# An expert stage with three up-projection buffers, TensorE turning two pairs ahead and doing down two pairs behind, and one PSUM bank for the down result

## The chip, the cores and the metric

The kernel runs on one core of a Trainium2 chip. The metric is the device time of one execution in microseconds; the median of the runs is compared, less is better. The engines are named as the profile names them: PE is TensorE (PEld its weight loads), DVE is VectorE, ACT is ScalarE, POOL is GpSimd, SP is SyncE.

## What is computed

The input is x with 16 sequences of 256 tokens and 128 features. A time-mixing block and a gated feed-forward block come first; they fill the first part of the kernel and the change leaves them as they are. The second part is a mixture of experts with eight experts, two per token:

```python
scores = einsum('btd,ed->bte', x, gate_w)
topk_scores, topk_idx = top_k(scores, 2)
topk_probs = softmax(topk_scores)
h12 = einsum('btd,ehd->bteh', x, w12)          # H = 256
h1, h2 = h12[..., :H], h12[..., H:]
hidden = silu(h1) * h2
expert_out = einsum('bteh,edh->bted', hidden, w3)
y = sum(total_probs[..., None] * expert_out, axis=-2)
```

Here x is the normalised output of the first part; y is added to it.

## The kernel before

Each engine has its own program, written by hand; semaphores named S["..."] order them (`after(eng, name, n)` waits until the semaphore has counted n).

The first part works through 8 chunks of 512 tokens. Its last steps choose two experts for every token and scatter each token's row to its experts' regions in DRAM (`rows_d`, 130 words a row: 128 features, a label that tells where the result goes, and a weight).

The expert stage then works on 72 slots of 128 rows, all of one expert each, two slots at a time: 36 pairs. For pair q:

- SP loads both slots' rows into `xg[q % 6]`, two DMAs (L284 to L296). There are BUFS = 6 such buffers. The load waits for `yo_ready` of pair q-6 (L294).
- PE turns the rows (`turn_rows`, L786 to L790) into `p_tr`; ACT copies that to `xgT` (`turned_rows`, L605).
- ACT copies the two experts' up weights to `w_up` (`expert_weights`, L612).
- PE does the up projection (`up`, L792 to L801), 8 matmuls of 128x128 (two records each in the trace), into `p_up`, which has two banks a pair.
- ACT takes tanh of the gate half (`th`, L599), DVE makes `gate_h` = (th + 1) * gate half and `hid` = gate_h * other half (L1052 to L1061).
- PE does the down projection (`down`, L803 to L814), 4 matmuls, into `p_r` for even and `p_f` for odd pairs. It waits for hid of q and for yo of q-2.
- DVE weighs the result (`weigh`, L1063 to L1073): a copy of the label from xg to `result_row`, and two multiplications by the weight that stands in xg, to `yo[q % 6]`. The second signals `yo_ready`.
- POOL scatters yo to `res_d` by the labels, two indirect DMAs (L436 to L443).

What order each engine takes is set by `rounds` (L217): an engine's steps are listed with a lag, and in round i it does each step for pair i minus its lag. PE has turn_rows with lag -1, up with 0, down with 1; ACT has turned_rows with -1, tanh with 0, the next weights with -2; DVE has gate_hidden with 0, weigh with 1. So in round i, PE turns pair i+1, does up of i and down of i-1, and DVE does gate_h and hid of i and weigh of i-1. An engine runs its list strictly in order, so a step that waits holds up all that stand behind it. Rounds 6 on run as a loop over six pairs; those at both ends are written out.

After the stage SP reads the results back (`o_all`), DVE and POOL add them to x_all, and ACT stores the output.

Of the kernel before, what the change touches and what calls it, by code (L numbers as in the profile page):

```python
# [5 lines left out]
F32 = mybir.dt.float32  # L6
# [3 lines left out]
ACT = mybir.ActivationFunctionType  # L10

B, L, D = 16, 256, 128
P = 128
# [3 lines left out]
CT = TPC * P  # L17
# [4 lines left out]
E, H = 8, 256  # L22
# [17 lines left out]
PAIRS = SLOTS // 2  # L40
BUFS = 6
EARLY = 3
NOWHERE = 2 * RESULTS


def build(nc, x_in, w_in, v_in, experts_in, out):
    ctx = ExitStack()
    with ctx:
        def sb(name, shape, dt=F32):
            return ctx.enter_context(nc.sbuf_tensor(name, shape, dt))  # L50

        def bank(name):
            return ctx.enter_context(nc.psum_tensor(name, [P, CT], F32))
# [60 lines left out]
        pair_slot = sb("pair_slot", [P, BUFS, PAIRS // BUFS]); used = sb("used", [P, TOPK, BUFS, PAIRS // BUFS])  # L114
        pair_end = sb("pair_end", [P, EARLY]); is_late = sb("is_late", [P, EARLY])
        late_wait = sb("late_wait", [P, EARLY], I32)
        rounds_used = sb("rounds_used", [P, TOPK, BUFS]); last_scatter = sb("last_scatter", [P, TOPK, BUFS], I32)

        w_exp = sb("w_exp", [P, E * EW])
        xg = [sb(f"xg{n}", [P, 2, ROW]) for n in range(BUFS)]  # L120
        xgT = [sb(f"xgT{n}", [P, 2, P]) for n in range(2)]
        w_up = [sb(f"w_up{n}", [P, 2, 2 * H]) for n in range(2)]
        th = sb("th", [P, 2, H]); gate_h = sb("gate_h", [P, 2, H])
        hid = [sb(f"hid{n}", [P, 2, H // P, P]) for n in range(2)]
        yo = [sb(f"yo{n}", [P, 2, D]) for n in range(BUFS)]
        result_row = [sb(f"result_row{n}", [P, 2], U32) for n in range(BUFS)]
        o_all = sb("o_all", [P, TOPK, TILES, D])
# [6 lines left out]

        p_up = [ctx.enter_context(nc.psum_tensor(f"p_up{n}", [P, 2, CT], F32)) for n in range(2)]
        p_h = [p_up[0][:, 0, :], p_up[0][:, 1, :]]; p_k = p_up[1][:, 0, :]; p_v = p_up[1][:, 1, :]
        p_tr = bank("p_tr"); p_r = bank("p_r"); p_tok = bank("p_tok"); p_f = bank("p_f")

        names = """x_first x_second x_rest weights_in vecs_in zeroed ident_ready halves ew_ready ew2_ready decay_ready
        ln1_stats ln1_moments ln1_var ln1_rstd z1_ready nm1_ready nm2_ready y1_ready z1_T xn_ready  # L140
# [14 lines left out]
        S = {n: sem(n) for n in names}  # L155
# [16 lines left out]
        def after(eng, name, count):  # L172

            if isinstance(count, int) and count <= 0:
                return
            eng.wait_ge(S[name], count)
# [40 lines left out]
        def rounds(eng, steps, first_round):  # L217

            lags = [lag for _, lag in steps]
            last_round = (PAIRS - 1 + min(lags) - (BUFS - 1)) // BUFS

            def turn(r, u):
                for step, lag in steps:
                    if not isinstance(r, int) or 0 <= r * BUFS + u - lag < PAIRS:
                        off, place = divmod(u - lag, BUFS)
                        step(r * BUFS + (u - lag), r + off, place)

            for i in range(min(lags), first_round * BUFS):  # L230
                turn(i // BUFS, i % BUFS)
            with eng.Fori(first_round, last_round + 1) as r:
                for u in range(BUFS):
                    turn(r, u)
            for i in range((last_round + 1) * BUFS, PAIRS + max(lags)):
                turn(i // BUFS, i % BUFS)
# [16 lines left out]
        def _(sp):  # L253
# [24 lines left out]
            sp.wait_ge(S["late_wait_ready"], 1)  # L278
            late = [sp.value_load(late_wait[0:1, q:q + 1], min_val=1, max_val=2) for q in range(EARLY)]

# [3 lines left out]
            def load(q, r, u):  # L284

                first_row = first_rows(q)
                if isinstance(q, int) and q < EARLY:

                    sp.wait_ge(S["late_rows"], late[q])
                elif isinstance(q, int) and q == EARLY:  # L290

# [19 lines left out]
        def _(pool):  # L311
# [12 lines left out]
            pool.wait_ge(S["pads"], 1)  # L324
            pool.memset(pad[:, D:D + 1].bitcast(I32), NOWHERE).then_inc(S["pads"], 1)
            pool.memset(ones_e[:, :], 1.0).then_inc(S["consts"], 1)
# [8 lines left out]
                .then_inc(S["consts"], 1)  # L335
            pool.iota(pair_end[:, :], pattern=[[2 * P, EARLY]], base=2 * P, **small).then_inc(S["consts"], 1)
            pool.iota(token_no[:, :], pattern=[[1, TILES]], base=0, channel_multiplier=TILES,
# [118 lines left out]
        def _(act):  # L456
# [142 lines left out]
            def tanh(q, _, u):  # L599

                after(act, "up_done", q + 1)
                after(act, "gate_h_ready", q)
                act.activation(th[:, :, :], p_up[u % 2][:, :, 0:H], ACT.Tanh, scale=0.5).then_inc(S["tanh_ready"], 1)  # L603

            def turned_rows(q, _, u):  # L605

                after(act, "xg_T", q + 1)
                after(act, "up_done", q - 1)
                act.activation(xgT[u % 2][:, :, :], p_tr[:, 0:2 * P].rearrange("p (n m) -> p n m", n=2), ACT.Copy)\
                    .then_inc(S["xgT_ready"], 1)  # L610

            def expert_weights(q, _, u):  # L612


                act.load(loaded, slot_w[0:1, bass.ds(q * 2, 2)])
                for n in range(2):
                    first_col = act.snap(loaded[n], min_val=0, max_val=(E - 1) * EW)
                    act.activation(w_up[u % 2][:, n, :], w_exp[:, bass.ds(first_col, 2 * H)], ACT.Copy)  # L618

            def next_expert_weights(q, r, u):  # L620
                if not isinstance(q, int) or q >= 2:
                    expert_weights(q, r, u)


            for q in range(2):
                expert_weights(q, 0, q)
            rounds(act, [(turned_rows, -1), (tanh, 0), (next_expert_weights, -2)], 1)

            for c in range(CHUNKS):
                act.wait_ge(S["higher_added"], c + 1)  # L630
# [4 lines left out]
        def _(pe):  # L635
# [156 lines left out]
            def up(q, _, u):  # L792

                after(pe, "xgT_ready", q + 1)
                for n in range(2):
                    for h in range(2 * H // P):
                        mm = pe.matmul(p_up[u % 2][:, n, h * P:(h + 1) * P], w_up[u % 2][:, n, h * P:(h + 1) * P],  # L799
                                       xgT[u % 2][:, n, :], start=True, stop=True)  # L800
                mm.then_inc(S["up_done"], 1)  # L801

            def down(q, _, u):  # L803

                pe.load(loaded, slot_w[0:1, bass.ds(q * 2, 2)])
                first_col = [pe.snap(value, min_val=0, max_val=(E - 1) * EW) for value in loaded]
                after(pe, "hid_ready", q + 1)
                after(pe, "yo_ready", q - 1)
                for n in range(2):
                    for j in range(2):  # L810
                        mm = pe.matmul((p_r, p_f)[u % 2][:, n * D:(n + 1) * D], hid[u % 2][:, n, j, :],  # L811
                                       w_exp[:, bass.ds(first_col[n] + (2 * H + j * D), D)],
                                       start=(j == 0), stop=(j == 1))
                mm.then_inc(S["down_done"], 1)  # L814

            rounds(pe, [(turn_rows, -1), (up, 0), (down, 1)], 1)

        @block.vector
        def _(dve):
# [224 lines left out]
            for k in range(TOPK):  # L1044
                tiles_until = cum[:, E - TOPK + k:E - TOPK + k + 1]
                last = dve.tensor_scalar(used[:, k, :, :], pair_slot[:, :, :], tiles_until, None, ALU.is_lt)
# [5 lines left out]
            def gate_hidden(q, _, u):  # L1052

                after(dve, "tanh_ready", q + 1)
                after(dve, "hid_ready", q)
                dve.scalar_tensor_tensor(out=gate_h[:, :, :], in0=th[:, :, :], scalar=1.0, in1=p_up[u % 2][:, :, 0:H],  # L1056
                                         op0=ALU.add, op1=ALU.mult).then_inc(S["gate_h_ready"], 1)
                after(dve, "gate_h_ready", q + 1)
                after(dve, "down_done", q - 1)
                dve.tensor_tensor(hid[u % 2][:, :, :, :].rearrange("p n j m -> p n (j m)"), gate_h[:, :, :],  # L1060
                                  p_up[u % 2][:, :, H:2 * H], ALU.mult).then_inc(S["hid_ready"], 1)  # L1061

            def weigh(q, r, u):  # L1063

                after(dve, "down_done", q + 1)
                after(dve, f"scattered{u}", r * 32)
                dve.tensor_copy(result_row[u][:, :].rearrange("p (n o) -> p n o", o=1),
                                xg[u][:, :, D:D + 1].bitcast(U32))
                for n in range(2):

                    last = dve.tensor_scalar(yo[u][:, n, :], (p_r, p_f)[u % 2][:, n * D:(n + 1) * D],
                                             xg[u][:, n, D + 1:D + 2], 0.5, ALU.mult, ALU.mult)
                last.then_inc(S["yo_ready"], 1)  # L1073

            rounds(dve, [(gate_hidden, 0), (weigh, 1)], 2)


            dve.wait_ge(S["x3_kept"], 16 * CHUNKS)
# [33 lines left out]
```

## Time and profile before

| | |
|---|---|
| device time, three runs | 374.52, 381.40, 383.66 us; median 381.4 us |
| device time of the profiled execution | 374.52 us |
| its span, first to last instruction | 372.4 us |
| busy in the span: PE, PEld, DVE, ACT, POOL | 283.4, 220.0, 249.7, 197.5, 215.6 us |
| mean granted TensorE clock | 0.884 of full |
| first transposes of the expert stage | 229.5 us |
| last yo of the expert stage | 356.2 us |

The profile covers one execution. The start and end of a matmul are modelled, so its busy time shows when PE had something in hand and not at what pace it could go. "issue" as a releaser means that nothing in the profile explains the wait, "remote" or "another core or an unknown queue" that no semaphore event was found for it. Clock is the share of full speed which the chip granted TensorE.

### The profile page before, as it was taken

The page shows a single profiled execution, that of the slowest core. Times are in us where ns is not written, and L with a number is a line of the kernel's source. Part 1 is how long each engine was busy: PE and PEld are TensorE (multiplying, and loading weights), DVE is VectorE, ACT ScalarE, POOL GpSimd, SP SyncE. Part 2 cuts the span into 40 slices and gives each one's busy share as a digit, 9 for nine tenths or more (in the row PEclk, how much of TensorE's full clock was granted, in tenths as well). Part 3 has the DMA queues.
Part 4 walks back from the last instruction along what each step waited for, and adds up shares of the span by engine and source line. Part 5 has one row for each costly group of instructions (what it writes and reads, how often), then busy time and mean ns, then how long its engine had stood idle before and what let it go on. Part 6 is the DMA issues. An engine that isn't in the chain of part 4 may idle for free.

```text
span 372.4 us, 6770 instructions
## 1 busy us (share of the span) xinstructions
PE 283.4 (76%) x1697; PEld 220.0 (59%) x1698; DVE 249.7 (67%) x790; ACT 197.5 (53%) x413; POOL 215.6 (58%) x227
## 2 busy tenths in 40 slices
PE   0488699998799698978792152999999999977710
PEld 0234366756366384856372022999999999877710
DVE  3089998999799979886426730466666666455685
ACT  2546588887656576656241121666666666455300
POOL 5132557267677677777865760156666666644582
PEclk9999699999989989869597585899999999969955
DMA  7910000001100110101111222223332333322683
GB/s 289 397 27 2 0 2 28 0 32 44 42 29 30 42 45 35 43 35 45 50 51 43 73 79 51 59 78 87 83 81 80 85 80 84 85 57 77 220 305 147
DMA packets 22406, 29.08 MB, mean 78 GB/s; under 512 B 4317, under 2 KB 15583, under 8 KB 22128
## 3 DMA queue, kind: packets, MB, share of 16 engines
q1 hardware_dynamic: 14832, 13.45, 12.3%
q0 software_dynamic: 4352, 8.47, 6.9%
q10 hardware_dynamic: 3200, 6.90, 4.9%
q8 instruction: 9, 0.15, 0.2%
q14 instruction: 13, 0.11, 0.1%
HBM read 15.09 MB, written 12.14 MB: 73 GB/s over the span
## 4 chain that ended last, share of the span: by engine, by line
PE 29%; DVE 26%; issue 17%; POOL 6%; another core or an unknown queue 3%; SPq 3%; ACT 1%; DVEq 1%; DMA 1%; POOLq 0%; ACTq 0%
PE p_up L799 16%; PE p_r L811 5%; PE p_f L811 4%; DVE st L825 3%; DVE rden L886 3%; POOL rows_d L416 3%; PE p_tr L789 2%; DVE x_all L249 2%; DVE spots L974 2%; DVE den L876 2%; PE p_up L714 1%; DVE mv L832 1%; DVE xm L930 1%; DVE num L880 1%
## 5 line engine op out<-in xcount | busy, mean ns | idle before, releaser
L441 POOL DMA_INDIRECT res_d<-yo,result_row x72 | 71.5, 993 | 64.2 <-issue 35.0
L416 POOL DMA_INDIRECT rows_d<-rows,pos x64 | 67.2, 1050 | 22.6 <-issue 22.3
L799 PE MATMUL p_up<-xgT,w_up 128*128 128x128 f32 x576 | 74.1, 283 | 0.7 <-issue 0.7
L799 PEld LDWEIGHTS p_up<-xgT,w_up 128*128 128x128 f32 x576 | 70.6, 200 | 1.1 <-issue 1.0
L1056 DVE SCALAR_TENSOR_TENSOR gate_h<-th,p_up 128x512 f32<-128x512 f32 x36 | 24.7, 687 | 61.0 <-issue 32.4
L618 ACT ACTIVATE w_up<-w_exp 128x512 f32 x72 | 41.6, 623 | 14.7 <-issue 11.7
L603 ACT ACTIVATE th<-p_up 128x512 f32<-128x512 f32 x36 | 21.5, 597 | 45.2 <-PE p_up L799 33.7
L714 PE MATMUL p_up<-ysum,w_sb 128*128 128x512 f32 x64 | 36.8, 684 | 3.1 <-POOL ysum L395 3.1
L726 PEld LDWEIGHTS p_f<-wfv_half,kk 128*128 128x128 f32 x256 | 32.6, 201 | 4.7 <-issue 4.3
L726 PE MATMUL p_f<-wfv_half,kk 128*128 128x128 f32 x256 | 33.6, 286 | 0.0
L886 DVE RECIPROCAL rden<-den 128x512 f32<-128x512 f32 x8 | 26.7, 3343 | 0.0
L1060 DVE TENSOR_TENSOR hid<-gate_h,p_up 128x512 f32<-128x512 f32 x36 | 24.7, 687 | 1.6
L811 PE MATMUL p_r<-w_exp,hid 128*128 x144 | 21.4, 294 | 4.7 <-DVE hid L1060 4.0
L348 POOL TENSOR_TENSOR rs<-var,neg_half 128x8 f32<-128x8 f32 (+1 forms) x4 | 11.6, 2911 | 21.2 <-DVE var L847 21.2
L559 ACT ACTIVATE hr<-p_up 128x512 f32<-128x512 f32 x32 | 18.8, 588 | 8.0 <-PE p_up L714 8.0
L789 PE MATMUL p_tr<-ident,xg 128*128 128x128 f32 x72 | 14.7, 288 | 10.6 <-DMA xg<-rows_d 10.5
L811 PEld LDWEIGHTS p_r<-w_exp,hid 128*128 128x128 f32 x144 | 18.2, 199 | 7.5 <-issue 7.5
L673 PE MATMUL p_up<-xn,w_mix 128*128 128x512 f32 x32 | 19.7, 703 | 3.6 <-ACT xn L487 3.6
L811 PE MATMUL p_f<-w_exp,hid 128*128 x144 | 20.8, 289 | 2.1 <-DVE hid L1060 1.9
L565 ACT ACTIVATE kk<-hr 128x512 f32<-128x512 f32 x32 | 20.2, 630 | 1.0
L811 PEld LDWEIGHTS p_f<-w_exp,hid 128*128 128x128 f32 x144 | 18.1, 197 | 3.8 <-issue 3.5
L645 PE MATMUL p_f<-w_sb,ident 128*128 128x512 f32 x10 | 7.4, 885 | 16.3 <-DMA w_sb<-weights 11.3
(153 smaller groups left out, 555.3 us busy)
## 6 DMA issues: line engine op xcount, KB each, us to landing
xg<-rows_d SPq DMA_DIRECT2D x72, 65.0 KB
o_all<-res_d SPq DMA_DIRECT2D x16, 256.0 KB, 4.8
w_exp<-experts ACTq DMA_DIRECT2D x1, 3072.0 KB, 16.9
x_all<-x SPq DMA_DIRECT2D x10, 256.0 KB, 2.3
out<-x_all ACTq DMA_DIRECT2D x8, 256.0 KB
x_all<-x SPq DMA_DIRECT2D x1, 1536.0 KB, 16.5
res_d<-yo,result_row POOLq DMA_INDIRECT x72
rows_d<-rows,pos POOLq DMA_INDIRECT x64
```

The source lines that it names most:

```text
L416: pool.indirect_dma_start(out=rows_d[:, :], out_offset=bass.IndirectOffsetOnAxis(ap=row, axis=0), in_=rows_of[is_last(c)][:, t, k, :], in_ ...
L441: pool.indirect_dma_start(out=res_d[:, :], out_offset=bass.IndirectOffsetOnAxis(ap=row, axis=0), in_=yo[u][:, n, :], in_offset=None, bound ...
L603: act.activation(th[:, :, :], p_up[u % 2][:, :, 0:H], ACT.Tanh, scale=0.5).then_inc(S["tanh_ready"], 1)
L618: act.activation(w_up[u % 2][:, n, :], w_exp[:, bass.ds(first_col, 2 * H)], ACT.Copy)
L714: pe.matmul(p_h[f % 2][:, :], W("Wfk")[:, f * P:(f + 1) * P], ysum[:, :, :].rearrange("p b l -> p (b l)"), start=True, stop=True)\
L726: mm = pe.matmul(p_f[:, t * P:(t + 1) * P], kk[:, f, t * P:(t + 1) * P], wfv_half[:, f * P:(f + 1) * P], start=(f == 0 and t == 0), stop=( ...
L789: mm = pe.transpose(p_tr[:, n * P:(n + 1) * P], xg[u][:, n, 0:D], ident[:, :])
L799: mm = pe.matmul(p_up[u % 2][:, n, h * P:(h + 1) * P], w_up[u % 2][:, n, h * P:(h + 1) * P], xgT[u % 2][:, n, :], start=True, stop=True)
L811: mm = pe.matmul((p_r, p_f)[u % 2][:, n * D:(n + 1) * D], hid[u % 2][:, n, j, :], w_exp[:, bass.ds(first_col[n] + (2 * H + j * D), D)], st ...
L886: dve.reciprocal(rden[:, :], den[:, :]).then_inc(S["rden_ready"], 1)
L1056: dve.scalar_tensor_tensor(out=gate_h[:, :, :], in0=th[:, :, :], scalar=1.0, in1=p_up[u % 2][:, :, 0:H], op0=ALU.add, op1=ALU.mult).then_i ...
L1060: dve.tensor_tensor(hid[u % 2][:, :, :, :].rearrange("p n j m -> p n (j m)"), gate_h[:, :, :], p_up[u % 2][:, :, H:2 * H], ALU.mult).then_ ...
```

## The change

Three things change, all in the expert stage.

- A constant UPS = 3 replaces the 2 in the buffers `xgT`, `w_up`, `hid` and `p_up`: three of each, used in turn. `up` gets a wait for hid of pair q-3, which read the same p_up. Three sets of weights are copied ahead of the stage, and next_expert_weights has lag -3.
- PE's lags become -2 for turn_rows and 2 for down, ACT's for turned_rows -2, DVE's for weigh 2.
- The third p_up takes the two PSUM banks that `p_tok` and `p_f` use in the first part. Down writes only `p_r`, so it waits for yo of q-1 (was q-2).

BUFS stays 6, and so do SP's program and POOL's.

```diff
+UPS = 3
@@
-        xgT = [sb(f"xgT{n}", [P, 2, P]) for n in range(2)]
-        w_up = [sb(f"w_up{n}", [P, 2, 2 * H]) for n in range(2)]
+        xgT = [sb(f"xgT{n}", [P, 2, P]) for n in range(UPS)]
+        w_up = [sb(f"w_up{n}", [P, 2, 2 * H]) for n in range(UPS)]
         th = sb("th", [P, 2, H]); gate_h = sb("gate_h", [P, 2, H])
-        hid = [sb(f"hid{n}", [P, 2, H // P, P]) for n in range(2)]
+        hid = [sb(f"hid{n}", [P, 2, H // P, P]) for n in range(UPS)]
@@
-        p_tr = bank("p_tr"); p_r = bank("p_r"); p_tok = bank("p_tok"); p_f = bank("p_f")
+        p_tr = bank("p_tr"); p_r = bank("p_r")
+        p_up.append(ctx.enter_context(nc.psum_tensor("p_up2", [P, 2, CT], F32)))
+        p_tok = p_up[2][:, 0, :]; p_f = p_up[2][:, 1, :]
@@ def turned_rows(q, _, u):
-                after(act, "up_done", q - 1)
+                after(act, "up_done", q - UPS + 1)
@@
-            for q in range(2):
+            for q in range(UPS):
                 expert_weights(q, 0, q)
-            rounds(act, [(turned_rows, -1), (tanh, 0), (next_expert_weights, -2)], 1)
+            rounds(act, [(turned_rows, -2), (tanh, 0), (next_expert_weights, -UPS)], 1)
@@ def up(q, _, u):
                 after(pe, "xgT_ready", q + 1)
+                after(pe, "hid_ready", q - UPS + 1)
@@ def down(q, _, u):
                 after(pe, "hid_ready", q + 1)
-                after(pe, "yo_ready", q - 1)
+                after(pe, "yo_ready", q)
                 for n in range(2):
                     for j in range(2):
-                        mm = pe.matmul((p_r, p_f)[u % 2][:, n * D:(n + 1) * D], hid[u % 2][:, n, j, :],
+                        mm = pe.matmul(p_r[:, n * D:(n + 1) * D], hid[u % UPS][:, n, j, :],
@@
-            rounds(pe, [(turn_rows, -1), (up, 0), (down, 1)], 1)
+            rounds(pe, [(turn_rows, -2), (up, 0), (down, 2)], 1)
@@ def gate_hidden(q, _, u):
-                after(dve, "down_done", q - 1)
+                after(dve, "down_done", q - UPS + 1)
@@ def weigh(q, r, u):
-                    last = dve.tensor_scalar(yo[u][:, n, :], (p_r, p_f)[u % 2][:, n * D:(n + 1) * D],
+                    last = dve.tensor_scalar(yo[u][:, n, :], p_r[:, n * D:(n + 1) * D],
@@
-            rounds(dve, [(gate_hidden, 0), (weigh, 1)], 2)
+            rounds(dve, [(gate_hidden, 0), (weigh, 2)], 2)
```

How the order moves is shown at two places. The first is PE's program in its loop, the round that does up of pair 7 (second round of the loop's body). The number behind a name is that of its buffer: xg2 holds pair 8, xg3 pair 9. Before:

```order
L176 REGISTER_ALU [waits xg_loaded2]
L789 MATMUL p_tr<-ident,xg2 128x128 [waits xgT_ready]
L789 MATMUL p_tr<-ident,xg2 128x128
L799 MATMUL p_up1<-xgT1,w_up1 128x128 [waits xgT_ready]
L799 MATMUL p_up1<-xgT1,w_up1 128x128 x7
L805 ISA
L805 TENSOR_LOAD slot_w
L806 ISA
L811 ISA [waits yo_ready,hid_ready]
L811 MATMUL p_r<-w_exp,hid0 128x128
```

After the change, the same round:

```order
L179 REGISTER_ALU [waits xg_loaded3]
L792 MATMUL p_tr<-ident,xg3 128x128 [waits xgT_ready]
L792 MATMUL p_tr<-ident,xg3 128x128
L803 MATMUL p_up1<-xgT1,w_up1 128x128 [waits hid_ready,xgT_ready]
L803 MATMUL p_up1<-xgT1,w_up1 128x128 x7
L809 ISA
L809 TENSOR_LOAD slot_w
L810 ISA
L815 ISA [waits yo_ready,hid_ready]
L815 MATMUL p_r<-w_exp,hid2 128x128
```

The round turned pair 8, one ahead; now it turns pair 9, two ahead. Its down was that of pair 6 (hid0 of two), behind up of the pair after it; now it is that of pair 5 (hid2 of three). The wait for xg stands at the head of the round, ahead of up and down.

The second place is DVE's program around the weigh of pair 3 (xg3, yo3). Before:

```order
L1056 SCALAR_TENSOR_TENSOR gate_h<-th,p_up0 128x512 [waits hid_ready,tanh_ready]
L1060 TENSOR_TENSOR hid0<-gate_h,p_up0 128x512 [waits down_done,gate_h_ready]
L1067 COPY result_row3<-xg3 128x2 [waits down_done]
L1071 TENSOR_SCALAR yo3<-p_f,xg3 128x128 x2
L1056 SCALAR_TENSOR_TENSOR gate_h<-th,p_up1 128x512 [waits hid_ready,tanh_ready]
```

After the change:

```order
L1060 SCALAR_TENSOR_TENSOR gate_h<-th,p_up2 128x512 [waits hid_ready,tanh_ready]
L1064 TENSOR_TENSOR hid2<-gate_h,p_up2 128x512 [waits down_done,gate_h_ready]
L1071 COPY result_row3<-xg3 128x2 [waits down_done]
L1075 TENSOR_SCALAR yo3<-p_r,xg3 128x128 x2
L1060 SCALAR_TENSOR_TENSOR gate_h<-th,p_up0 128x512 [waits hid_ready,tanh_ready]
```

Weigh of pair 3 stood behind gate_h and hid of pair 4 (p_up0 of two buffers). Now it stands behind those of pair 5 (p_up2 of three), one round later.

## Rows read from the trace of the kernel before

**Rows 1.** Windows: from:to, length, busy us of PE, PEld, DVE, ACT, POOL, clock, DMA.

```profile
129.00:176.80 47.80, 41.05 (x226) 31.84 (x227) 39.44 (x149) 30.80 (x62) 36.97 (x38) 0.86 0.12 40
...
235.00:320.00 85.00, 84.27 (x707) 80.35 (x706) 53.27 (x134) 55.73 (x111) 48.65 (x51) 1.00 0.30 79
```

**Rows 2.** Timeline, PE, a late pair: start, length, line, operation, count.

```profile
316.42 0.38 PE L789 MATMUL p_tr<-ident,xg 128*128 128x128 f32 x2
```

**Rows 3.** Timeline, all engines, from 220: in brackets idle time and what ended it.

```profile
222.60 1.37 ACT L618 ACTIVATE w_up<-w_exp 128x512 f32 x2 [0.75 <-issue]
...
238.45 1.95 PE L799 MATMUL p_up<-xgT,w_up 128*128 128x128 f32 x16
...
240.44 0.60 ACT L603 ACTIVATE th<-p_up 128x512 f32<-128x512 f32 x1 [1.33 <-PE p_up L799]
...
241.13 0.38 PE L789 MATMUL p_tr<-ident,xg 128*128 128x128 f32 x2
...
244.03 0.38 PE L789 MATMUL p_tr<-ident,xg 128*128 128x128 f32 x2
```

**Rows 4.** Timeline, all engines, one pair in the steady part.

```profile
261.56 0.60 DVE L1071 TENSOR_SCALAR yo<-p_f,xg 128x128 f32<-128x128 f32 x2
...
262.68 0.60 ACT L603 ACTIVATE th<-p_up 128x512 f32<-128x512 f32 x1 [1.02 <-PE p_up L799]
262.71 0.38 PE L789 MATMUL p_tr<-ident,xg 128*128 128x128 f32 x2
...
262.93 1.95 PE L799 MATMUL p_up<-xgT,w_up 128*128 128x128 f32 x16
...
263.31 0.69 DVE L1056 SCALAR_TENSOR_TENSOR gate_h<-th,p_up 128x512 f32<-128x512 f32 x1 [1.14 <-issue]
...
264.03 0.69 DVE L1060 TENSOR_TENSOR hid<-gate_h,p_up 128x512 f32<-128x512 f32 x1
264.21 0.97 POOL L441 DMA_INDIRECT res_d<-yo,result_row  x1 [0.30 <-issue]
...
264.70 0.60 DVE L1071 TENSOR_SCALAR yo<-p_r,xg 128x128 f32<-128x128 f32 x2
...
264.86 1.15 PE L811 MATMUL p_f<-w_exp,hid 128*128 x8
...
265.82 0.60 ACT L603 ACTIVATE th<-p_up 128x512 f32<-128x512 f32 x1 [1.02 <-PE p_up L799]
```

**Rows 5.** Waits from 210 to 350: who <- for whom, total us, times, longest.

```profile
ACT th L603 <- PE p_up L799: 31.3, 27, 3.0
...
PE p_tr L789 <- DMA xg<-rows_d: 10.5, 2, 9.7
```

**Rows 6.** Chain that ended last, from 220: start, length, what.

```profile
320.75 4.92 another core or an unknown queue
...
339.42 3.50 issue
```

**Rows 7.** Timeline, SP's own queue: loads of xg.

```profile
230.14 0.89 SPq L296 DMA_DIRECT2D xg<-rows_d  x2
...
262.33 0.33 SPq L296 DMA_DIRECT2D xg<-rows_d  x1
262.85 0.33 SPq L296 DMA_DIRECT2D xg<-rows_d  x1
```

**Rows 8.** Chain that ended last, from 228 to 233.

```profile
229.04 1.90 DMA xg<-rows_d
...
230.98 0.69 PE p_tr L789 x2
```

**Rows 9.** Timeline, all engines, the end of the stage.

```profile
351.62 0.60 ACT L603 ACTIVATE th<-p_up 128x512 f32<-128x512 f32 x1 [2.49 <-PE p_up L799]
...
353.81 1.65 PE L811 MATMUL p_f<-w_exp,hid 128*128 x8 [1.94 <-DVE hid L1060]
...
355.58 0.59 DVE L1071 TENSOR_SCALAR yo<-p_f,xg 128x128 f32<-128x128 f32 x2
```

More of the change, by code:

```diff
@@ L602, in tanh @@
                 after(act, "gate_h_ready", q)
-                act.activation(th[:, :, :], p_up[u % 2][:, :, 0:H], ACT.Tanh, scale=0.5).then_inc(S["tanh_ready"], 1)
+                act.activation(th[:, :, :], p_up[u % UPS][:, :, 0:H], ACT.Tanh, scale=0.5).then_inc(S["tanh_ready"], 1)
             def turned_rows(q, _, u):
                 after(act, "xg_T", q + 1)
-                after(act, "up_done", q - 1)
-                act.activation(xgT[u % 2][:, :, :], p_tr[:, 0:2 * P].rearrange("p (n m) -> p n m", n=2), ACT.Copy)\
+                after(act, "up_done", q - UPS + 1)
+                act.activation(xgT[u % UPS][:, :, :], p_tr[:, 0:2 * P].rearrange("p (n m) -> p n m", n=2), ACT.Copy)\
                     .then_inc(S["xgT_ready"], 1)
@@ L617, in expert_weights @@
                     first_col = act.snap(loaded[n], min_val=0, max_val=(E - 1) * EW)
-                    act.activation(w_up[u % 2][:, n, :], w_exp[:, bass.ds(first_col, 2 * H)], ACT.Copy)
+                    act.activation(w_up[u % UPS][:, n, :], w_exp[:, bass.ds(first_col, 2 * H)], ACT.Copy)
             def next_expert_weights(q, r, u):
-                if not isinstance(q, int) or q >= 2:
+                if not isinstance(q, int) or q >= UPS:
                     expert_weights(q, r, u)
-            for q in range(2):
+            for q in range(UPS):
                 expert_weights(q, 0, q)
-            rounds(act, [(turned_rows, -1), (tanh, 0), (next_expert_weights, -2)], 1)
+            rounds(act, [(turned_rows, -2), (tanh, 0), (next_expert_weights, -UPS)], 1)
             for c in range(CHUNKS):
@@ L796, in up @@
                 after(pe, "xgT_ready", q + 1)
+                after(pe, "hid_ready", q - UPS + 1)
                 for n in range(2):
                     for h in range(2 * H // P):
-                        mm = pe.matmul(p_up[u % 2][:, n, h * P:(h + 1) * P], w_up[u % 2][:, n, h * P:(h + 1) * P],
-                                       xgT[u % 2][:, n, :], start=True, stop=True)
+                        mm = pe.matmul(p_up[u % UPS][:, n, h * P:(h + 1) * P], w_up[u % UPS][:, n, h * P:(h + 1) * P],
+                                       xgT[u % UPS][:, n, :], start=True, stop=True)
                 mm.then_inc(S["up_done"], 1)
@@ L1055, in gate_hidden @@
                 after(dve, "hid_ready", q)
-                dve.scalar_tensor_tensor(out=gate_h[:, :, :], in0=th[:, :, :], scalar=1.0, in1=p_up[u % 2][:, :, 0:H],
+                dve.scalar_tensor_tensor(out=gate_h[:, :, :], in0=th[:, :, :], scalar=1.0, in1=p_up[u % UPS][:, :, 0:H],
                                          op0=ALU.add, op1=ALU.mult).then_inc(S["gate_h_ready"], 1)
                 after(dve, "gate_h_ready", q + 1)
-                after(dve, "down_done", q - 1)
-                dve.tensor_tensor(hid[u % 2][:, :, :, :].rearrange("p n j m -> p n (j m)"), gate_h[:, :, :],
-                                  p_up[u % 2][:, :, H:2 * H], ALU.mult).then_inc(S["hid_ready"], 1)
+                after(dve, "down_done", q - UPS + 1)
+                dve.tensor_tensor(hid[u % UPS][:, :, :, :].rearrange("p n j m -> p n (j m)"), gate_h[:, :, :],
+                                  p_up[u % UPS][:, :, H:2 * H], ALU.mult).then_inc(S["hid_ready"], 1)
             def weigh(q, r, u):
```

## The prediction

> **What bounds the kernel now.** The busy time by window comes first [rows 1]. From 235 to 320 us TensorE is busy for 84.27 of 85 us at a granted clock of 1.00, DVE for 63% and ACT for 66%. That looks like a stage bound by TensorE, but a busy TensorE need not run at its own pace. So next the starts of the transposes: pair 4 at 241.13 and, 24 pairs later, 316.42 [rows 2, 3], which is 75.29 / 24 = 3.14 us a pair. The first pairs were quicker at the same 26 matmul records: 241.13 to 244.03, 2.90 us [rows 3]. So 0.24 us a pair are lost.
>
> The pair at 262 us [rows 4] shows where. Down starts at 264.86, when up (262.93 + 1.95 = 264.88) ends, but also 0.14 us after hid ended (264.03 + 0.69 = 264.72): down of a pair waits for hid of that pair, hid for gate_h, gate_h for th. And th starts at 265.82, 0.94 us after up's last matmul, where it followed up by 0.04 us in the first pairs (238.45 + 1.95 = 240.40, th at 240.44) [rows 3]. This wait of th for up is the longest between two engines that compute, 27 times and 31.3 us [rows 5]. The chain that ended last has two holes besides, 4.92 us at 320.75 and 3.50 us at 339.42 [rows 6].
>
> One wait is nearly absent: PE waits for a loaded xg twice, 10.5 us, all of it at the start of the stage [rows 5]. Why is the point. An xg buffer is used again six pairs later, and SP may load it only when weigh of its last pair has ended, as weigh still reads label and weight from it. In the rows yo ends at 261.56 + 0.60 = 262.16 [rows 4], SP issues the two halves at 262.33 and 262.85 [rows 7], a second half lands 1.90 us after its issue (229.04 to 230.94), and the transposes start at 230.98 [rows 8]. So xg can be turned 0.17 + 0.52 + 1.94 = 2.63 us after yo. Today weigh of pair q-6 comes in the round of up of q-5, and the transposes of q in the round of up of q-1. Between them lie four rounds, 12.6 us, for a chain worth about 7.5.
>
> **The change, part by part.** *The lags.* Weigh moves one round later, behind gate_hidden of two pairs on, and the transposes one round earlier. Of the four rounds two are left: in round q-4 DVE does gate_h and hid of q-4 and then weigh of q-6; in round q-2 PE turns q and then does up of q-2. The cycle over these two rounds:
> - th to the end of yo: 262.68, 263.31, 264.03, 264.70 + 0.60 = 265.30 [rows 4], 2.62 us
> - the end of yo to the transposes: 2.63 us
> - the transposes to the end of up: 262.71 to 264.88 [rows 4], 2.17 us
> - the end of up to th: 0.04 us in the first pairs, 0.94 us in the steady state. I take 0.04, since the late th comes in rows where down stands ready behind up but for hid, a wait which the change removes; 0.94 goes into the range
>
> The sum is 7.46 us for two pairs, 3.73 a pair, against 2 x 2.90 = 5.80 us of matmuls. PE then stands before the transposes for 1.66 us every second pair. Queued behind that wait on PE are up of q-2 and down of q-4; th, hid, weigh and POOL's scatter wait for those, and SP's next load for weigh. The cycle is closed, so nothing hides it. It holds for the loads of pairs 6 to 35, which is 30 pairs: 30 x (3.73 - 3.14) = +17.7 us. With the late th it would be 8.36 / 2 = 4.18 a pair, +31.2 us.
>
> *The start.* Up of pair 0 now stands behind the transposes of three pairs. The third load's second half is issued at 230.14 + 0.89 - 0.33 = 230.70 [rows 7] and lands at 232.60. The transposes take 0.69 us there [rows 8], so up starts at 233.33 and not at 231.67. A pair of transposes behind it (0.22 us, 262.71 to 262.93) is saved: +1.4 us.
>
> *The end.* Today the last yo ends 4.55 us after the last th (351.62 to 355.58 + 0.59) [rows 9]. Afterwards two downs follow weigh of pair 33, each behind the weigh before it: 2.62 + 2 x (0.14 + 1.15 + 0.71) = 6.62 us, +2.1. (0.14 is hid to down, 1.15 a down [rows 4], 0.71 its end, 353.81 + 1.65, to the end of yo, 356.17 [rows 9].) DVE's last additions and the stores come behind that yo and move with it.
>
> *One bank for down.* Down of q must wait for weigh of q-1. From a down's start to the next up's end is a pair's PE time, 3.14, then 0.04 to th, 2.62 to yo, and about 0.20 to the next down but one: 6.00 us over two pairs, 3.00 a pair, or 3.45 with the late th. Under the longer cycle this costs nothing more. The Trainium skill (Perfetto Trace Analysis, Matmuls) wants independent matmul groups rotated through PSUM banks, so that reading one out overlaps the next; by that rule this edit would be what slows the kernel, and the sum with it alone would be that of the first rival below. The rows make its cycle the shorter one.
>
> *The rest.* A third set of weights is copied ahead of the stage, 1.37 us on ACT [rows 3]; the two sets end at 223.97 and no pair is turned before its load lands, the second being issued only at 229.04 [rows 8]: nothing, and 1.37 without that cover. Up waits for hid of q-3, which ends 2.04 us after its th, with two pairs of PE work (5.80 us) as cover: nothing. Down waits for a hid two rounds old, so today's 0.24 us go; that gain is in the 3.14 which the longer cycle replaces. POOL's scatters take 0.97 + 0.30 us [rows 4], 2.54 a pair, under 3.73: nothing. The first stage keeps its order: nothing.
>
> The sum is 17.7 + 1.4 + 2.1 = +21.2 us. The profiled execution took 374.5 us (span 372.4), which gives 395.7. The runs shown have their median at 381.4 us, 6.9 above it; on that scale the forecast is 402.5 us. The two holes are counted as staying.
>
> **The rivals.** *The bank alone.* If the load is hidden after all, the cycle over the one bank is left: 30 x (3.00 - 3.14) + 3.5 = -0.7 us, or with the late th 30 x (3.45 - 3.14) + 3.5 = +12.8; 381 to 394 us. For that the load may take no more than 2.63 - 1.46 = 1.17 us, while a half alone needs 1.90. Chance 0.08.
>
> *Faster: PE back to back.* This is the step of the first pairs, 2.90 us: 32 x (2.90 - 3.14) = -7.7; the holes are covered by the longer lag, -8.4; start and end cost +3.5. Together -12.6, 369 us. It needs the whole cycle within 5.80 us, so a load of at most 0.97 us after yo: there it is decided, and the row of 1.90 us speaks against it. Chance 0.05.
>
> *The clock.* With 5.80 of 7.46 us PE would be busy for 78%, in gaps of 1.66 us that come every 7.5 us. A window of the first stage with PE busy for 41.05 of 47.80 us, 86%, had a mean granted clock of 0.86, part of it at the lower level of 1.2 GHz [rows 1]. At a mean of 0.85 PE's leg grows from 2.17 to 2.55 us, 30 x 0.19 = +6, 408 us; at 1.2 GHz throughout it doubles, +33, 435 us. For it speaks that the gap returns every time; against it, that PE works densely between gaps. The Trainium skill (TensorE: Matmul & The Clock Gate, HAM oscillation) tells of a kernel whose waits for loads let the clock fall at every one of them; no row here has such a pattern yet. Chance 0.20.
>
> **How the numbers follow.** The forecast, the cycle over the load at full clock, has the remaining 0.67. Its own range goes from both holes gone (-8.4) to the late th (+13.5): 394 to 416 us. The whole range takes in the profiled run as base with the holes all but gone (395.7 - 8.4 = 387.3) and most of the clock's rival: 388 to 420 us. About 2% is what a measurement of this kernel tells from no change, so 373.8 to 389.0 us is within it. Slower has the forecast and the clock, 0.87; within 2% 0.08, mostly the bank alone; faster 0.05.
>
> **What the profile of the changed kernel would show.** Right: PE's transposes wait for xg about every second pair for 1.5 to 1.8 us, so some 15 times; starts of up 3.6 to 4.2 us apart on average; SP's loads still 0.17 us behind yo; PE's busy share in the stage near 78%; no long wait of down for yo. Wrong: pairs 2.9 to 3.2 us apart with xg landed ahead of its transposes, as then the cycle is not closed or the load is quicker. In size only: th still 0.9 us behind up, or a granted clock well below 1.00 between 240 and 350 us.

## The result and the profile after

The change makes the kernel slower: 406.41 us (median of 12 runs, 396.82 to 414.0) against 382.57 us (12 runs, 373.46 to 387.94), a ratio of 1.0616 with a 95% interval of 1.0506 to 1.0726; every run of after lies above every run of before. Forecast were 402.5 us, 388 to 420. The ratio and its interval are taken from the quickest runs of each kernel alone, 373.46 to 376.97 us of before and 396.82 to 400.05 us of after. The profiled execution of after took 407.7 us, about its median; that of before, 374.5 us, was one of its quickest. So the two traces stand 33 us apart (spans 405.6 and 372.4) where the medians stand 23.8 apart, and what is read below from one trace against the other shows some 9 us more loss than the medians have.

The windows of after for the stretch of [rows 1] (from:to, length, busy us of PE, PEld, DVE, ACT, POOL, clock, DMA):

```profile
235.00:320.00 85.00, 66.63 (x509) 63.16 (x508) 38.34 (x94) 40.62 (x80) 34.09 (x36) 0.93 0.21 55
```

PE had been busy for 84.27 of these 85 us, now for 66.63, 78%, and the granted clock fell from 1.00 to 0.93. The waits of after from 210 to 395, as in [rows 5]:

```profile
ACT th L606 <- PE p_up L803: 38.9, 23, 3.0
PE p_tr L792 <- DMA xg<-rows_d: 31.2, 21, 9.6
...
ACT th L606 <- remote: 17.0, 5, 5.1
...
PE p_r L815 <- DVE yo L1075: 12.5, 8, 4.5
```

The second row is the new wait: two times and 10.5 us before, 21 times and 31.2 us now. Without the one at the start (9.6) that is 20 waits of 1.08 us. From the transposes of pair 10 to those of pair 34 it takes (367.03 - 263.82) / 24 = 4.30 us a pair, against (340.39 - 259.50) / 24 = 3.37 in the trace of before, its two holes among them.

The cycle itself, in the timeline of after, from one pair's transposes to those two pairs on:

```profile
341.69 0.33 SPq L299 DMA_DIRECT2D xg<-rows_d  x1
...
344.29 0.43 PE L792 MATMUL p_tr<-ident,xg 128*128 128x128 f32 x2 [1.03 <-DMA xg<-rows_d]
344.56 1.95 PE L803 MATMUL p_up<-xgT,w_up 128*128 128x128 f32 x16
...
346.55 0.60 ACT L606 ACTIVATE th<-p_up 128x512 f32<-128x512 f32 x1 [1.40 <-PE p_up L803]
...
347.90 0.69 DVE L1064 TENSOR_TENSOR hid<-gate_h,p_up 128x512 f32<-128x512 f32 x1
...
348.58 0.60 DVE L1075 TENSOR_SCALAR yo<-p_r,xg 128x128 f32<-128x128 f32 x2
...
349.34 0.33 SPq L299 DMA_DIRECT2D xg<-rows_d  x1
...
351.88 0.32 PE L792 MATMUL p_tr<-ident,xg 128*128 128x128 f32 x1 [0.99 <-DMA xg<-rows_d]
```

Transposes to the end of up 2.22 us (344.29 to 346.51), 0.04 to th, 2.63 to the end of yo (349.18), 0.16 to SP's first issue, 2.70 from yo to the transposes: 7.59 us for two pairs. The prediction had 2.17 + 0.04 + 2.62 + 2.63 = 7.46.

But 7.59 is 3.80 a pair, and the stage ran at 4.30. The rest is in other places of the same trace:

```profile
264.09 1.95 PE L803 MATMUL p_up<-xgT,w_up 128*128 128x128 f32 x16
...
264.73 0.97 POOL L444 DMA_INDIRECT res_d<-yo,result_row  x1 [0.62 <-issue]
...
266.01 0.97 POOL L444 DMA_INDIRECT res_d<-yo,result_row  x1 [0.30 <-issue]
...
267.60 0.60 ACT L606 ACTIVATE th<-p_up 128x512 f32<-128x512 f32 x1 [2.93 <-remote]
268.23 0.69 DVE L1060 SCALAR_TENSOR_TENSOR gate_h<-th,p_up 128x512 f32<-128x512 f32 x1 [4.27 <-ACT th L606]
...
269.62 0.59 ACT L606 ACTIVATE th<-p_up 128x512 f32<-128x512 f32 x1
...
270.48 1.15 PE L815 MATMUL p_r<-w_exp,hid 128*128 x8 [1.40 <-DVE yo L1075]
```

Up ends at 266.04, its th starts at 267.60: 1.56 us late, 0.62 us after the end of a scatter that POOL had begun directly behind another (266.01 + 0.97 = 266.98). DVE's weigh stands behind the late gate_h, and down, with one bank, behind that weigh. The row of before that the prediction set aside reads alike: a scatter ends at 264.21 + 0.97 = 265.18, th starts at 265.82, 0.64 us later [rows 4].

### The profile page after: what moved, and what is told of

Same layout as the page of the kernel before. It is cut to its first block, busy times and chain, and to the rows that moved or that the text cites. A ratio compares the mean times of both kernels' runs of the same rounds, so it can differ in the third digit from the quotient of the medians.

```text
span 405.6 us, 6814 instructions
## 1 busy us (share of the span) xinstructions
PE 287.5 (71%) x1697; PEld 223.5 (55%) x1698; DVE 248.0 (61%) x790; ACT 198.8 (49%) x413; POOL 214.9 (53%) x227
## 4 chain that ended last, share of the span: by engine, by line
DVE 26%; issue 25%; PE 16%; POOL 6%; another core or an unknown queue 5%; DMA 4%; SPq 3%; ACT 2%; DVEq 1%; ACTq 1%; POOLq 0%
PE p_up L803 10%; DMA xg<-rows_d 4%; DVE st L829 3%; PE p_r L815 3%; DVE rden L890 3%; POOL rows_d L419 3%; DVE gate_h L1060 2%; DVE yo L1075 2%; PE p_tr L792 2%; DVE x_all L252 1%; DVE den L880 1%; ACT th L606 1%; SPq L299 1%; DVE mv L836 1%
## 5 line engine op out<-in xcount | busy, mean ns | idle before, releaser
L803 PE MATMUL p_up<-xgT,w_up 128*128 128x128 f32 x576 | 78.5, 296 | 0.0
L803 PEld LDWEIGHTS p_up<-xgT,w_up 128*128 128x128 f32 x576 | 75.6, 212 | 0.0
L815 PE MATMUL p_r<-w_exp,hid 128*128 x288 | 42.1, 293 | 13.7 <-DVE yo L1075 12.5
L815 PEld LDWEIGHTS p_r<-w_exp,hid 128*128 128x128 f32 x288 | 37.7, 204 | 16.2 <-issue 16.2
L792 PE MATMUL p_tr<-ident,xg 128*128 128x128 f32 x72 | 16.8, 320 | 32.5 <-DMA xg<-rows_d 31.2
L729 PEld LDWEIGHTS p_up<-wfv_half,kk 128*128 128x128 f32 x256 | 32.6, 201 | 4.7 <-issue 4.3
L729 PE MATMUL p_up<-wfv_half,kk 128*128 128x128 f32 x256 | 33.6, 286 | 0.0
L792 PEld LDWEIGHTS p_tr<-ident,xg 128*128 128x128 f32 x72 | 8.7, 156 | 38.0 <-issue 30.6
L612 ACT ACTIVATE xgT<-p_tr 128x256 f32<-128x256 f32 x36 | 13.5, 376 | 28.7 <-PE p_tr L792 15.5
L1075 DVE TENSOR_SCALAR yo<-p_r,xg 128x128 f32<-128x128 f32 x72 | 21.7, 344 | 0.0
```

What stands on the lines that cost most here:

```text
L729: mm = pe.matmul(p_f[:, t * P:(t + 1) * P], kk[:, f, t * P:(t + 1) * P], wfv_half[:, f * P:(f + 1) * P], start=(f == 0 and t == 0), stop=( ...
L792: mm = pe.transpose(p_tr[:, n * P:(n + 1) * P], xg[u][:, n, 0:D], ident[:, :])
L803: mm = pe.matmul(p_up[u % UPS][:, n, h * P:(h + 1) * P], w_up[u % UPS][:, n, h * P:(h + 1) * P], xgT[u % UPS][:, n, :], start=True, stop=True)
L815: mm = pe.matmul(p_r[:, n * D:(n + 1) * D], hid[u % UPS][:, n, j, :], w_exp[:, bass.ds(first_col[n] + (2 * H + j * D), D)], start=(j == 0) ...
L1075: last = dve.tensor_scalar(yo[u][:, n, :], p_r[:, n * D:(n + 1) * D], xg[u][:, n, D + 1:D + 2], 0.5, ALU.mult, ALU.mult)
```

## The experiments

Pace means, for every kernel, the start of the transposes of pair 34 minus that of pair 10, over 24, from its profiled execution, so each pace is that of one execution. First four kernels that undo parts of the change, timed side by side with before (380.09 us there).

**Nine xg buffers.** After, with

```diff
-BUFS = 6
+BUFS = 9
```

> The kernel after with nine xg, yo and result_row buffers instead of six, lags and the one bank as they are. The load theory: the load of pair q now waits for weigh of q-9, five rounds before its transposes, so the closed cycle over the load (two rounds, 7.46 us or more) is open. The transposes then wait for xg fewer than 6 times after the start, and what is left is the cycle over the one bank, 3.00 us a pair (3.45 with the late th): 381 to 394 us. The bank theory (the one bank is what slows the stage) and the clock or late-th theories: more buffers change nothing, 400 us or more, with waits of the transposes merely moved to down.

400.04 us, ratio 1.0578 (1.0487 to 1.0670). Neither theory's number. The load is hidden, as its waits show (3 for xg, the longest at the start), and other waits have taken its place:

```profile
ACT th L606 <- PE p_up L803: 38.6, 14, 4.5
...
PE p_r L815 <- DVE yo L1075: 31.3, 15, 3.5
ACT th L606 <- remote: 20.7, 7, 3.0
PE p_tr L792 <- DMA xg<-rows_d: 11.3, 3, 9.4
```

Up to pair 27 th is 1.5 to 3.1 us behind up in every second pair and 0.6 to 2.2 us in those between, and down waits for yo. The pace is 4.27 us, as good as unchanged.

**Two banks for down**, p_up with two buffers:

```diff
-p_r[:, n * D:(n + 1) * D], hid
+(p_r, p_f)[u % 2][:, n * D:(n + 1) * D], hid
-after(pe, "yo_ready", q)
+after(pe, "yo_ready", q - 1)
```

> The kernel after with two banks for down, as before, in place of the third p_up (up waits for hid of q-2); lags and six xg buffers as they are. The load theory: the cycle over the load does not pass the bank, so the transposes still wait about every second pair and the time stays within 2% of the kernel after, 398 to 414 us. The bank theory: down no longer waits for yo of the pair before, and the time falls to 381 to 388 us.

400.81 us, 1.0539 (1.0419 to 1.0659): beside the kernel after, as the load theory had it, and the transposes still wait for xg (22 times, 42.4 us). The bank alone is not the cause.

**Transposes one pair ahead**, the rest as after:

```diff
-rounds(act, [(turned_rows, -2), (tanh, 0), (next_expert_weights, -UPS)], 1)
+rounds(act, [(turned_rows, -1), (tanh, 0), (next_expert_weights, -UPS)], 1)
@@
-rounds(pe, [(turn_rows, -2), (up, 0), (down, 2)], 1)
+rounds(pe, [(turn_rows, -1), (up, 0), (down, 2)], 1)
```

> The kernel after with the transposes and their copy one pair ahead, as before, and down, weigh and the one bank as after. The load theory: three rounds lie between weigh of q-6 and the transposes of q, 8.7 us at 2.90 us a pair for a chain of 7.5 to 8.4, so xg lands ahead of the transposes and the time is that of the bank's cycle, 3.00 to 3.45 us a pair: 380 to 393 us. If the early transposes are not the cause, the time stays at 400 us or more.

401.27 us, 1.0649 (1.0547 to 1.0752). The load is hidden here too (3 waits for xg), and again nothing is won in time; the pace is 4.10.

**Both**: two banks, and the transposes one pair ahead.

> Down and weigh two pairs behind, as after, but the transposes one pair ahead and two banks for down, as before (three hid and xgT buffers, two p_up and w_up). The load theory with the bank's cycle as the next bound: neither is left, the late th is covered by the longer lag, and PE works back to back at 2.90 to 3.05 us a pair: 369 to 379 us, faster than both kernels. If the late th or POOL's scatters bound the stage, the time stays at that of the kernel before, 378 to 386 us.

391.01 us against 380.09, no interval; pace 3.65. Two thirds of the loss in pace over before is gone, but this is no gain. Th is up to 4.7 us late, and ACT's copy of the turned rows waits in the same way for the transposes. Its timeline:

```profile
259.22 0.38 PE L790 MATMUL p_tr<-ident,xg 128*128 128x128 f32 x2
...
263.68 0.38 ACT L610 ACTIVATE xgT<-p_tr 128x256 f32<-128x256 f32 x1 [3.19 <-remote]
264.11 0.44 PE L790 MATMUL p_tr<-ident,xg 128*128 128x128 f32 x2 [1.83 <-issue]
```

The transposes end at 259.60, their copy starts 4.08 us later, after 3.19 us in which ACT had nothing else to do, and PE's next transposes stand behind it. My theory, the load and then the bank, did not stand by itself: a second cause was at work in all four. What they have in common are down and weigh two pairs behind. The next four leave out POOL's scatters.

**No scatters**, in after, in the kernel with nine buffers, in before, and in the one with both parts undone:

```diff
-rounds(pool, [(scatter, 0)], 0)
...
+for k in range(TOPK):
+    pool.dma_start(res_d[k * TOKENS:(k + 1) * TOKENS, :].rearrange("(p t) d -> p t d", p=P), x_all[:, :, :])\
...
-after(dve, f"scattered{u}", r * 32)
```

DVE's wait for earlier scatters goes with them. It is not what the scatters cost: in the traces of before, after and nine buffers no wait of DVE is put down to a scatter.

> The kernel after without POOL's 72 scatters: results are not placed by label; instead POOL copies x_all into res_d with two plain transfers at the start of the stage, so the output is not the reference's. Lags, buffers and waits among PE, ACT, DVE and SP are as after. Theory S (while POOL issues scatters one behind the other, PE's signals arrive late; that, and the load cycle, are the two costs): th follows up by 0.04 us for all pairs once the two plain transfers are over, and what is left is the load cycle, 7.5 to 7.6 us for two pairs, with the transposes waiting for xg once in each of these: 3.75 to 3.8 us a pair. Rival P (PE's signals are late for a reason of PE's own, such as the density of its work): th stays 0.6 to 1.6 us behind up in many pairs and the pairs stay at 4.3 us.

> The kernel with nine xg buffers, without POOL's scatters in the same way (the output is not the reference's). Theory S: neither the load cycle nor the late signals are left, only the one bank: 3.0 us a pair, with down waiting for yo by 0.1 to 0.3 us and no wait of the transposes for xg; the stage is 0.8 us a pair shorter than with nine buffers and scatters. Rival P: th is 1.5 to 3 us behind up as with scatters, 3.9 us a pair.

> The kernel before without POOL's scatters in the same way (the output is not the reference's). Theory S: th follows up by 0.04 us throughout, hid is there before up of the next pair ends, and the pairs go at 2.90 us where they went at 3.14; the two holes of 4.9 and 3.5 us are gone. Rival P: th stays 0.94 us late, 3.14 us a pair.

> Two banks for down, transposes one pair ahead, down and weigh two pairs behind, without POOL's scatters in the same way (the output is not the reference's). Theory S: 2.90 us a pair, PE back to back, no wait of th, of the transposes or of down inside the stage. Rival P: th stays up to 4.6 us behind up, 3.4 us a pair.

Each of these four ran once. The plain transfers hold up the first load by some 10 us, so only the pace is compared. In all four th follows up by 0.04 us in every pair.

| us a pair | with scatters | without |
|---|---|---|
| before | 3.37 | 2.90 |
| two banks, transposes one ahead | 3.65 | 2.90 |
| nine buffers | 4.27 | 3.05 |
| after | 4.30 | 3.85 |

Theory S holds and P falls. Without scatters the two cycles of the prediction stand alone: the load's at 3.85 (7.59 / 2 = 3.80 in its even part), the bank's at 3.05 where it put 3.00, and PE back to back at 2.90. The waits of after without scatters, from 260 to 345, and those with nine buffers:

```profile
ACT th L606 <- PE p_up L803: 29.9, 22, 1.5
...
PE p_tr L792 <- DMA xg<-rows_d: 16.7, 21, 1.9
```

```profile
ACT th L606 <- PE p_up L803: 26.5, 28, 1.1
PEld p_r L815 <- issue: 1.1, 5, 0.3
```

The 21 waits for xg are gone with nine buffers, and 0.3 us at most is left before a down. (A wait of th for up is no loss here: ACT is ahead.) The two causes cover each other: without scatters nine buffers win 0.80 us a pair, with them 0.03; scatters cost 0.45 us a pair in after, 1.22 with nine buffers. Of the 0.45 some 0.19 stand in three ups at a lower clock behind long waits (see the clock below); without scatters none of these came inside the stretch.

What the scatters do to PE is more than a late signal. The first of the two holes that the prediction named in before, 4.92 us at 320.75, shows it:

```profile
319.85 1.95 PE L799 MATMUL p_up<-xgT,w_up 128*128 128x128 f32 x16
...
322.75 1.92 PE L799 MATMUL p_up<-xgT,w_up 128*128 128x128 f32 x14
323.71 0.97 POOL L441 DMA_INDIRECT res_d<-yo,result_row  x1 [0.30 <-issue]
324.91 0.27 PE L799 MATMUL p_up<-xgT,w_up 128*128 128x128 f32 x1 [0.24 <-issue]
325.63 0.36 PE L799 MATMUL p_up<-xgT,w_up 128*128 128x128 f32 x1 [0.45 <-issue]
325.70 0.60 ACT L603 ACTIVATE th<-p_up 128x512 f32<-128x512 f32 x1 [4.94 <-remote]
```

Th at 325.70 belongs to the up that ended at 321.80. PE, in the middle of the next up and with no semaphore to wait for, stood still as well, for 0.24 and 0.45 us, and its last matmul came within 0.07 us of the late th.

**Scatters spaced, in before**: POOL fills a scratch tile behind each scatter and the next waits for that.

```diff
+after(pool, "paced", q * 2 + n + 1)
...
+pool.memset(pace[:, u * 2 + n, :], 0.0).then_inc(S["paced"], 1)
```

> The kernel before with POOL's scatters spaced: behind each, POOL fills a scratch tile (128x128, 0.2 us by the rows of such fills), and the next scatter waits for that, so scatters of a pair start 1.45 to 1.55 us apart instead of 1.27; 0.2 x 2 us a pair more work on POOL, which had 0.6 us a pair left. Theory S1 (a scatter directly behind another is what holds PE's signals back): th follows up by much less than 0.94 us, the pairs go at 2.95 to 3.05 us and the two holes are gone: 368 to 377 us. Rival S2 (any scatter under way holds them, spaced or not): th stays 0.9 us behind, and the time stays at 379 to 386 us or grows, since POOL's step of 3.0 us nears the pair's.

```profile
265.25 0.98 POOL L442 DMA_INDIRECT res_d<-yo,result_row  x1 [0.78 <-issue]
...
265.53 1.95 PE L802 MATMUL p_up<-xgT,w_up 128*128 128x128 f32 x16
...
267.22 0.97 POOL L442 DMA_INDIRECT res_d<-yo,result_row  x1 [0.78 <-issue]
...
267.51 0.60 ACT L606 ACTIVATE th<-p_up 128x512 f32<-128x512 f32 x1 [0.72 <-issue]
```

396.7 us, 1.0266 (1.0179 to 1.0354). The wait cost more than I had put: scatters stand 1.97 us apart, not 1.5. The time is as the rival S2 had it, the lateness as S1 had it. Th starts 0.03 us after up's end (267.48), with a scatter under way, and so for 33 pairs; PE works back to back at 2.90 us for 20 pairs. Then POOL, at 3.94 us a pair, has used up the six yo buffers, and its wait says so:

```profile
DVE result_row L1070 <- DMA res_d<-yo,result_row: 38.9, 18, 6.7
```

The distance is not all that this edit changes: POOL now stands idle for 0.78 us ahead of a scatter, and the two scatters of a pair have different bounds.

**Spaced, with two banks and the transposes one ahead:**

> Two banks for down, transposes one pair ahead, down and weigh two pairs behind, with the scatters spaced in the same way. Without scatters its pairs went at 2.90 us, with them at 3.3 us, with th up to 4.7 us behind up where three or more scatters ran back to back. Theory S1: the bursts are broken up, no th is more than 1.5 us late, pairs at 3.0 to 3.1 us bound by POOL: 370 to 380 us. Rival S2: late th as before the spacing, 386 to 396 us.

399.23 us, 1.0374 (1.0281 to 1.0467): the same picture, no late th up to pair 33, pairs at 2.90 us up to pair 23, then POOL's pace. That is the lateness of S1 at a time above what either theory gave.

**Spaced less**: before, and the next scatter doesn't wait for the fill.

> The kernel before with the same fill of a scratch tile (0.23 us) behind every scatter, but the next scatter no longer waits for that fill to be over (a pair's first scatter waits for fills of the pair before alone), so the step should be 0.97 + 0.23 + 0.30 = 1.50 us instead of the 1.97 of the kernel spaced first, which left th 0.04 us behind up while POOL was not behind. Theory S1: the space of 0.5 us between two scatters is enough; th 0.04 us late, pairs at 3.0 us (two steps of POOL) without holes: 368 to 376 us, faster than the kernel before by 2 to 4%. Rival S3 (what counts is how many scatters in so much time, not whether one stands directly behind another): at 1.50 us a step th is 0.5 to 1 us late again and the time is that of the kernel before, 378 to 386 us.

374.45 us (372.9 to 375.25) against 383.38 (374.32 to 390.01), without an interval: the quickest run of before beside it is as quick, so this stays open as a gain; the pace is 3.32 against 3.37. The scatters of a pair came 1.35 us apart, and th is 0.9 to 1.1 us late as in before. S1's number for the lateness was wrong at this distance.

**Spaced inside the pair alone**, by a longer fill:

> The kernel before with a fill of a scratch tile (128x416, 0.45 us) between the two scatters of a pair alone, not waited for, so that the second starts 1.55 to 1.62 us behind the first instead of 1.27; POOL's work is then 2.85 to 2.9 us a pair. In the kernel spaced by 1.35 to 1.80 us th was still 1.0 us behind up, spaced by 1.97 it was not. Theory S1 with its point between: a space of 0.6 us in the pair is enough, since up's signal falls beside the pair's second scatter; th 0.04 us late, 2.90 to 3.0 us a pair, 366 to 374 us. Rival S3 (it takes 2 us a scatter): th 0.9 us late or later, 3.14 us a pair or more, and the time is that of the kernel before, 374 to 386 us.

386.84 us, 1.0301 (1.0205 to 1.0397): no gain, at a pace of 3.79. Distances of 1.60 and 1.28 us in turn are not enough either. POOL's timeline, and ACT's behind it:

```profile
313.12 0.97 POOL L443 DMA_INDIRECT res_d<-yo,result_row  x1 [0.17 <-issue]
314.39 0.97 POOL L443 DMA_INDIRECT res_d<-yo,result_row  x1 [0.30 <-issue]
...
315.99 0.97 POOL L443 DMA_INDIRECT res_d<-yo,result_row  x1 [0.16 <-issue]
...
317.49 0.60 ACT L609 ACTIVATE th<-p_up 128x512 f32<-128x512 f32 x1 [5.36 <-PE p_up L805]
```

Six scatters follow each other closely here, the last ending at 316.96; th starts 0.53 us later, 4.1 us after its up. Between the last two distances, 1.6 and 1.97 us, no run stands.

## Why the prediction was right, and where it was not

**The cycle over the load: right.** Each leg came within 0.07 us of its row, the sum at 7.59 for 7.46, and nine buffers take it away where nothing else is in the way: 3.85 to 3.05 us a pair without scatters. With scatters they win 0.03, so in the kernel as it stands the cycle alone does not set the time. The waits of the transposes came 20 times, not 15, at 1.08 us, not 1.66: in the even part both pairs of a cycle wait, 1.03 and 0.37 us, in place of one.

**The step that failed: 0.04 us from up to th.** I took it because down no longer stands ready behind up, and left 0.94 to the range. But a down that stands ready is not what makes th late: with PE's program as in before, th is on time without scatters and with spaced ones. It comes late with scatters in close succession, and nothing in the change thins those out. The row of the first pairs whose 0.04 us I used, th at 240.44, stands ahead of the stage's first scatter (240.49). The line that put the scatters at nothing, 2.54 us under 3.73, weighed POOL's own time alone. So the stage lost more than the sum's 17.7 us: from up of pair 6 to up of pair 35 it takes 24.2 us more in these two traces. From the first transposes to up of pair 6 it is 6.5 us for the 1.4 of the start (a th 1.6 us late and two waits for xg fall into it), and from up of pair 35 to the last yo 5.5 for the 2.1 of the end. There th of pair 35 came 2.6 us behind up, and two downs took 2.07 us each in place of 1.15, at a clock of 0.50:

```profile
384.50:391.00 6.50, 4.14 (x16) 3.56 (x16) 1.70 (x8) 0.00 (x0) 3.88 (x4) 0.50 0.90 293
```

Together 36.2, less 3 around the stage, are the 33 us between the traces. That 402.5 lay near 406.4 is partly luck: the stage lost 15 us more than the sum's 21.2, and what took most of that back stands in no term of the sum, the 3 us around the stage and the 9 us by which the medians lie closer together than the two traces. Which parts of the 36.2 these 9 us are, no trace tells. In the paces the scatters cost about as much in before (0.47 us a pair) as in after (0.45), so a comparison of the two kernels alone would not have shown them.

**The bank alone: its price right, its place wrong.** 3.05 for 3.00 without scatters. But with the load open the kernel did not fall to 381 to 394 us, as this rival had it, but stayed at 400. The Trainium skill (Perfetto Trace Analysis, Matmuls) has independent matmul groups rotate through PSUM banks; the runs agree, at 0.15 us a pair (3.05 for 2.90).

**PE back to back: refused by the trace as forecast**, but its 2.90 us is what before does once nothing holds PE's signals (2.90 without scatters): the 0.24 us of the first part of the prediction are those signals, and in the kernel before they are worth 0.47 us a pair with the holes.

**The clock: a part.** Behind some long waits of PE it fell. The two windows at one of the four ups of 3.1 to 3.6 us:

```profile
322.00:327.00 5.00, 1.83 (x15) 1.46 (x14) 4.02 (x10) 2.97 (x7) 1.86 (x2) 0.89 0.17 40
327.00:331.10 4.10, 4.10 (x19) 4.10 (x20) 0.00 (x0) 0.38 (x1) 2.02 (x3) 0.50 0.25 69
```

PE was busy for 1.83 of 5.00 us, and then had 1.2 GHz for an up of 3.62 us in place of 1.95. The four together cost 5.8 us. But waits for loads alone did not bring it: without scatters after keeps 1.00 from 279 to 363 us with a wait for xg in nearly every pair. The Trainium skill (TensorE: Matmul & The Clock Gate, HAM oscillation) tells of a kernel whose clock falls at every wait for a load, each of them longer than the matmuls between two. The run without scatters, with waits of about 1 us for 2.90 us of matmuls a pair, has none as long as that, so no run here shows that case.

**Why lags made the late signals worse** is a reading, not shown: a late th makes DVE do two pairs' gate_h, hid and weigh in a row (yo at 269.63 and 271.74, 2.1 us apart), so four scatters follow closely, and the next signal of PE falls among them. With lag 1 PE's down waits for the same hid, which keeps the pairs, and the scatters, apart.

## To carry to other kernels

When lags move, count for every buffer the rounds between its last reader and its next writer, and add up the chain that closes there: that gave the cycle to 2% before any run. But a wait in the trace whose cause one cannot name (here 0.94 us between two engines) belongs into the forecast at its full size, and its cause is to be looked for in what other engines do in that moment. Where two causes each fill the same gap, taking one away shows nothing: the price of one is seen only with the other gone.

## What the runs showed of the hardware

- A signal of TensorE (up's, the transposes') reached the waiting engine late while GpSimd issued indirect DMAs close behind each other, up's by up to 4.7 us (two banks, transposes one ahead). It came mostly 0.4 to 1.0 us after the end of one of them, at times while one was under way. With scatters 1.97 us apart, or none, it came after 0.04 us. Signals from ACT to DVE were on time in the same stretches: gate_h began at most 0.03 us after th and DVE's own work allowed it.
- In some of the longest of these delays PE's matmuls stood still too, in the middle of an up and at a clock of 1.00; in before they went on together with the late signal (325.63 and 325.70). So it was not always the signal alone that was held. Why, whether by GpSimd's issuing or by the transfers behind it, and from which distance on, no run tells.
